# Zero pads of the expert areas: four indexed transfers from GpSimd for each half, in place of fifteen from SyncE

## The chip, the cores and the metric

The kernel runs on one core of a Trainium2 chip. The metric is the device time of one execution in microseconds (us). Engines are TensorE (PE in the rows), VectorE (DVE), ScalarE (ACT), GpSimd (POOL) and SyncE (SP, whose own instruction queue the rows call SPq).

## The reference, cut to what matters

One block of a gated cross-attention model, for 32 sequences of 128 tokens of width 128, all in float32:

```
x = x + tanh(g_xattn) * attention(layernorm(x), ctx)      # 16 heads, 77 context rows a sequence
h = layernorm(x)
x = x + tanh(g_ffn) * (shared(h) + routed(h) + h)
shared(h) = gelu(h @ sW1 + sb1) @ sW2 + sb2               # 512 hidden
weights   = softmax(h @ gW + gb)                          # 15 experts
routed(h) = sum over the 3 best experts e of weights[e] * (gelu(h @ rW1[e] + rb1[e]) @ rW2[e] + rb2[e])   # 256 hidden
```

So each of the 4,096 tokens goes to 3 of 15 experts.

## The kernel before, in words

**Attention stage.** It goes over 32 tiles t, one sequence each, in groups of four. TensorE makes scores, their transposed form, values and projections; ScalarE the exponentials; VectorE the maxima. Behind it by two groups runs the routing: second layernorm, expert scores, the three best, and for each token and choice a row number (row_of). The tokens are cut into two halves of 16 sequences. Each half has an area in device memory, rows_by_expert (xd), with 4,096 rows for each expert. GpSimd scatters the normalised rows of the tokens there with indexed transfers, L605, 128 rows of 512 bytes each, 48 for each half. In the tile loop GpSimd issues three in each tile, each behind a wait for the exponentials of ScalarE; the last 35 go out in the expert stage, one or two for each unit.

**Tables.** When a half is routed, TensorE, VectorE and TensorE again turn the counts of the experts into a table (`table`, in four steps): which blocks of rows hold tokens. For half 0 that is in tiles 25 and 26, for half 1 in units 15 to 18. SyncE and VectorE read the table's words (L434 and others) and address with them.

**Pads.** A block has 256 rows, a unit 128 or 256 of one or two experts. The last block of an expert is not full, so the 128 rows behind the last token of each expert are overwritten with zeros. In the kernel before SyncE does that, `pad_rows`, L415 to L420: a load of a register with the row numbers of two experts (L417), and for each of 15 experts a transfer of 128 rows of 512 bytes (L420) from a tile of zeros. Half 0's go out in tiles 27 (eight) and 29 (seven); half 1's between units 18 and 29, one or two for each unit, in the loop that also loads rows (L442, L445), loads the weights of paired units (L452) and stores results (L548).

**Expert stage.** 64 units, 32 for each half, numbered from 0; three of four take a block of one expert, the fourth (a paired one) two parts of 128 rows. For each: SyncE loads rows (`load_rows`), TensorE turns them (L1556), ScalarE and VectorE split them in two parts for exactness (L829, L1095), TensorE multiplies (L1571, L1574 to L1576), ScalarE applies gelu (L851), TensorE multiplies again (L1599), VectorE adds the bias (L1125), SyncE stores the result in outs_by_block (L548). The first load of each half (unit 0, unit 32) waits for the table, for all scatters of the half, and for its pads (L427 to L430). Row loads run two units ahead of the loop and stores four behind, all in one order on SyncE; four row buffers and four result buffers are there.

**The end.** GpSimd fetches the results of each token with 96 indexed transfers (L667), 48 for each half. The first waits for all stores of half 0, the 49th for all of half 1. VectorE combines them, SyncE writes the output. TensorE does the shared expert meanwhile.

The order of every engine's work is written out by hand in its loop; semaphores tie the engines together. Lines that matter, from the expert stage of SyncE:

```
if u + 2 < NU: load_rows(u + 2)
if u % NX == 2: load_pair_w1(u // NX)
store_rows(u - NY)
if 18 <= u < 30:
    sp.wait_ge(pads_ready, 2)
    for e in range((u - 18) * E // 12, (u - 17) * E // 12): pad_rows(1, e)
```

Of the kernel before, what the change touches and what calls it, by code (L numbers as in the profile page):

```python
# [17 lines left out]
def flamingo_kernel(nc, x, ctxT, g_xattn, g_ffn, wqT, wkT, wvT, woT, w1_chunks, b1_cols, sW2, w2_experts, b2, sb2,  # L18
# [40 lines left out]
    VP = 64  # L59
    ROUTE = 8  # L60
    BACK = 14
    TABLE = 6
    PIECES = -(-NCH // 4)
    TABLE_AT = HALF * GB + 9
# [15 lines left out]
    with ExitStack() as ctx:  # L80
# [34 lines left out]
        slot_iota = con[:, at:at + SLOTS]  # L115
        unit_iota = con[:, at + SLOTS:at + SLOTS + NT]
        spare_words = con[0:1, at + SLOTS + NT:at + SLOTS + NT + 3]
        after_r = sb("after_r", [P, P], F32R)
        ones_r = sb("ones_r", [P, P], F32R)
        ident_sb = sb("ident_sb", [P, P])  # L120
# [2 lines left out]
        gelu_probe = sb("gelu_probe", [P, 2])  # L123
        gates = sb("gates", [P, 2])
        tanh_g = sb("tanh_g", [P, 2])
        zeros = sb("zeros", [P, 4 * D])

        stats1 = sb("stats1", [P, GB, 6])
        stats2 = sb("stats2", [P, 2 * GB, 6])
# [34 lines left out]
        block_at = sb("block_at", [P, SLOTS])  # L164
        unit_at = sb("unit_at", [P, NT])
        block_words = sb("block_words", [1, 2 * NW, 3], I32)
        pad_count = sb("pad_count", [1, EP])
        pad_pair = sb("pad_pair", [1, EP], I32)
        moved = sb("moved", [P, 2, 3, E])
        where, past = (m.rearrange("p (t k e) -> p t k e", k=K, e=E) for m in (x2T[:, 0:GB * HALF // 2 * K * E],  # L170
                                                                              oT[:].rearrange("p u t -> p (u t)")[:, 0:GB * HALF // 2 * K * E]))
# [59 lines left out]
        q_sent = sem("q_sent")  # L231
        k_sent = sem("k_sent")
        pads_ready = sem("pads_ready")
        pads_counted = sem("pads_counted")

        zeroed = sem("zeroed")
        v_zeroed = sem("v_zeroed")
# [115 lines left out]
        def _(sp):  # L353
# [56 lines left out]
                    sp.wait_ge(w1_ready, p - 1)  # L410
                sp.dma_start(w_raw[:, p % 2, 0:ends - p * 4, :], w1_chunks[:, p * 4:ends, :]).then_inc(w_raw_in[p % 2], 16)

            pad_words = {}

            def pad_rows(h, e):  # L415
                if e % 2 == 0:
                    pad_words[h, e // 2] = sp.value_load(pad_pair[0:1, h * EP // 2 + e // 2:h * EP // 2 + e // 2 + 1], min_val=0, max_val=(1 << 24) - 1)  # L417
                word = pad_words[h, e // 2]
                count = word % AREA if e % 2 == 0 else word // AREA
                sp.dma_start(xd[h][bass.ds(count + e * AREA, P), :], zeros[:, 0:D]).then_inc(pads_in[h], 16)  # L420

            words, unit_pairs, experts = {}, {}, {}

            def load_rows(u):
                half, v = divmod(u, NB)
                if v == 0:
                    sp.wait_ge(table_ready, TABLE * (half + 1))  # L427
                    sp.wait_ge(scattered[half], HALF * GB * K * 16)
                    sp.wait_ge(pads_in[half], E * 16)
                    sp.wait_ge(spare_in, 2 * 16)  # L430
                if u == 0:
                    sp.wait_ge(w1_ready, PIECES)
                if v % NX == 0:
                    _, (words[u // NX], pairs, experts[u // NX]) = nc.values_load_multi_w_load_instructions(  # L434
                        block_words[0:1, u // NX, :], engines=[mybir.EngineType.SP], min_val=0, max_val=(1 << 24) - 1, skip_runtime_bounds_check_because=WORD_BOUND)
                    unit_pairs[u // NX] = nc.s_assert_within(pairs, 0, (1 << 18) - 1, skip_runtime_bounds_check_because=PAIR_BOUND)
                if u >= NX:
                    sp.wait_ge(turned, u - NX + 1)
                if not paired(u):
                    word = words[u // NX]  # L440
                    code = word % 256 if v % NX == 0 else word // (1 << 8) % 256 if v % NX == 1 else word // (1 << 16)
                    sp.dma_start(x_rows[u % NX], xd[half][bass.ds(code * BLK, BLK), :].rearrange("(p c) d -> p c d", c=BC)).then_inc(rows_in[u % NX], 16)  # L442
                    return
                for code, i in ((unit_pairs[u // NX] % 512, 0), (unit_pairs[u // NX] // 512, 1)):
                    sp.dma_start(x_rows[PAIRED][:, i, :], xd[half][bass.ds(code * P, P), :]).then_inc(rows_in[PAIRED], 16)  # L445
# [67 lines left out]
            for t in range(B):  # L513
                g, o = divmod(t, GB)
                if t >= 1:
                    sp.wait_ge(s_done, t * HG)
                if (t - 2) % 3 == 0 and 2 <= (t - 2) // 3 + 1 < PIECES:
                    load_w1((t - 2) // 3 + 1)
                if o == 0 and 1 <= g < NG - 1:
                    load_k(g + 1, 0, 12)  # L520
                    load_q(g + 1)
                if o == 1 and g + 4 < NG:
                    load_x(g + 4)
                if o == 1 and g + 3 < NG:
                    load_ctx(g + 3)
                if o == 2 and g + 2 < NG:
                    send_q(g + 2)
                if o == 3 and g + 2 < NG:
                    send_k(g + 2)
                if 25 <= t < 28:  # L530
                    load_w2(t - 25)
                if t == 27 or t == 29:
                    sp.wait_ge(pads_ready, 1)
                    for e in range(EP // 2) if t == 27 else range(EP // 2, E):
                        pad_rows(0, e)

            for u in range(NX):
                load_rows(u)
# [11 lines left out]
            for u in range(NX, NU):  # L550
                if u == NX:
                    load_rows(u)
                    load_rows(u + 1)
                if u + 2 < NU:
                    load_rows(u + 2)
                if u % NX == 2:
                    load_pair_w1(u // NX)
                store_rows(u - NY)
                if 18 <= u < 30:
                    sp.wait_ge(pads_ready, 2)  # L560
                    for e in range((u - 18) * E // 12, (u - 17) * E // 12):
                        pad_rows(1, e)
            for u in range(NU - NY, NU):
                store_rows(u)

# [8 lines left out]
        @block.gpsimd  # L574
        def _(pool):
            pool.memset(half_pow[:], -0.5)
            pool.memset(pad_count[:], 0.0)
            pool.memset(zeros[:], 0.0).then_inc(zeroed, 1)
            pool.memset(chosen[:].bitcast(F32), 0.0)
            pool.memset(ones_r[:].bitcast(F32), 1.0).then_inc(zeroed, 1)  # L580
# [19 lines left out]
            def scatter(r, first, end):  # L600
                half = r // HALF
                if first == 0:
                    pool.wait_ge(rows_placed, r + 1)
                for m in range(first, end):
                    nc.gpsimd.indirect_dma_start(xd[half][:, :], bass.IndirectOffsetOnAxis(ap=row_of[:, r, m:m + 1], axis=0),  # L605
                                                 xn2_all[:, r * GB + m // K, :], None).then_inc(scattered[half], 16)

            pool.memset(k_heads[:, 0, 0:2].bitcast(F32), 0.0).then_inc(k_zeroed, 1)
            pow1(0)
# [22 lines left out]
            for t in range(B):  # L632
                g, o = divmod(t, GB)
                r = g - 2
                if t == 0:
                    pow1(2)
                if o == 3 and g + 3 < NG:
                    pow1(g + 3)
                if o == 2 and g >= 1:
                    pow2(g - 1)  # L640
                s = r if o == 3 else r - 1
                if s >= 0:
                    m = (o + 1) % GB * K
                    pool.wait_ge(exp_done, t * HG + 1)
                    scatter(s, m, m + 1)
                    if t < B - 1:
                        pool.wait_ge(exp_done, t * HG + 2)
                        pool.wait_ge(max_done, (t + 1) * HG + 3)
                        scatter(s, m + 1, m + 2)
                        pool.wait_ge(exp_done, t * HG + 4)  # L650
                        scatter(s, m + 2, m + 3)
# [20 lines left out]
            while given < len(later):  # L672
# [3 lines left out]
                    given += 1  # L676
                if u == 1:
                    pow2(NG - 1)
                u += 1
            given = 0  # L680
            for u in range(NB + 1, NU):
# [223 lines left out]
        def _(dve):  # L905
# [149 lines left out]
            def table(h, step):  # L1055
                ps = table_ps
                if step == 0:
                    dve.wait_ge(counted, h + 1)
                    nc.vector.tensor_tensor(pad_count[:, 0:E], ps[0:1, 16:16 + E], expert_base[0:1, :], ALU.subtract).then_inc(pads_counted, 1)
                    dve.wait_ge(pads_counted, h + 1)  # L1060
                    by_pair = pad_count[:].rearrange("a (w k) -> a w k", k=2)
                    nc.vector.scalar_tensor_tensor(pad_pair[:, h * EP // 2:(h + 1) * EP // 2], by_pair[:, :, 1], float(AREA), by_pair[:, :, 0], ALU.mult, ALU.add
                                                   ).then_inc(pads_ready, 1)
                    nc.vector.tensor_copy(counts[:], ps[0:EP, 0:2]).then_inc(counts_out, 1)
                elif step == 1:
                    dve.wait_ge(expanded, h + 1)
                    nc.vector.tensor_tensor(filled[:, 0:2], ps[:, 2:4], floors, ALU.is_gt).then_inc(filled_step, 1)
                    dve.wait_ge(filled_step, h + 1)
                    nc.vector.tensor_tensor(filled[:, 2:3], filled[:, 1:2], filled[:, 0:1], ALU.subtract).then_inc(filled_out, 1)
# [288 lines left out]
        def _(pe):  # L1358
# [145 lines left out]
            def table(h, step):  # L1504
                ps = table_ps
                if step == 0:
                    pe.wait_ge(route_step, (HALF * (h + 1) - 1) * ROUTE + 8)
                    nc.tensor.matmul(ps[0:2, 16:16 + EP], ones_r[:, 0:2], seen[:, h, :], start=True, stop=True)
                    nc.tensor.matmul(ps[0:EP, 0:2], seen[:, h, :], ones_r[:, 0:2], start=True, stop=True).then_inc(counted, 1)
                elif step == 1:  # L1510
                    pe.wait_ge(counts_out, h + 1)
# [279 lines left out]
```

## Time and profile before

| What | Value |
|---|---|
| median of 3 runs | 413.09 us (412.99 to 416.5) |
| profiled execution | 411.89 us, of which the span 410.1 us |
| busy share of the span | TensorE 88%, VectorE 69%, ScalarE 64%, GpSimd 56% |
| mean granted clock of TensorE | 0.964 |
| chain that ended last | TensorE 55%, GpSimd 11%, VectorE 8%, SyncE's queue 7%, DMA 7%, issue 7% |

The span is the time between the first and the last instruction in the profile; the profiled execution's own time is a little longer. A time in a row counts from the start of the span. A busy share is a mean over the span: the stages have different limits.

### The profile page before, as it was taken

The page shows a single profiled execution, that of the slowest core. Times are in us where ns is not written, and L with a number is a line of the kernel's source. Part 1 is how long each engine was busy: PE and PEld are TensorE (multiplying, and loading weights), DVE is VectorE, ACT ScalarE, POOL GpSimd, SP SyncE. Part 2 cuts the span into 40 slices and gives each one's busy share as a digit, 9 for nine tenths or more (in the row PEclk, how much of TensorE's full clock was granted, in tenths as well). Part 3 has the DMA queues.
Part 4 walks back from the last instruction along what each step waited for, and adds up shares of the span by engine and source line. Part 5 has one row for each costly group of instructions (what it writes and reads, how often), then busy time and mean ns, then how long its engine had stood idle before and what let it go on. Part 6 is the DMA issues. An engine that isn't in the chain of part 4 may idle for free.

```text
span 410.1 us, 11515 instructions
## 1 busy us (share of the span) xinstructions
PE 360.2 (88%) x3728; PEld 317.9 (78%) x3728; DVE 282.3 (69%) x963; ACT 261.2 (64%) x592; POOL 227.8 (56%) x245
## 2 busy tenths in 40 slices
PE   3479989999999999999999977689999989999920
PEld 1247868787878888787999977679999888999920
DVE  6366877888788888786667765527877541878762
ACT  4338888988979896779665534436665655656200
POOL 6860110166767566565477561005777777777771
PEclk9979999999999999999999999969999999999975
DMA  5658674739373548635476655366777752233331
GB/s 148 160 148 236 202 185 142 178 117 235 121 199 123 166 157 228 214 105 194 119 217 208 188 169 149 116 180 182 218 222 225 211 167 63 77 103 78 104 84 38
DMA packets 62658, 65.35 MB, mean 159 GB/s; under 512 B 9476, under 2 KB 53252, under 8 KB 62600
## 3 DMA queue, kind: packets, MB, share of 16 engines
q1 hardware_dynamic: 55880, 51.26, 43.2%
q0 software_dynamic: 6352, 13.02, 11.0%
q8 instruction: 31, 0.51, 0.5%
q10 hardware_dynamic: 368, 0.34, 0.3%
q14 instruction: 27, 0.22, 0.2%
HBM read 38.48 MB, written 25.76 MB: 157 GB/s over the span
## 4 chain that ended last, share of the span: by engine, by line
PE 55%; POOL 11%; DVE 8%; SPq 7%; issue 7%; DMA 7%; ACT 3%; POOLq 0%; DVEq 0%; ACTq 0%
PE psum L1599 10%; POOL k_heads L667 9%; PE psum L1432 8%; PE psum L1449 6%; PE psum L1412 3%; PE psum L1571 3%; DVE max_cols L952 3%; PE psum L1556 3%; POOL q_stack L667 2%; PE psum L1574 2%; PE psum L1575 2%; PE psum L1576 2%; PE psum L1379 2%; DMA q_stack<-q_split 2%; PE psum L1422 2%
## 5 line engine op out<-in xcount | busy, mean ns | idle before, releaser
L605 POOL DMA_INDIRECT rows_by_expert<-xn_all,row_of x96 | 95.3, 993 | 53.9 <-ACT probs L748 22.9
L851 ACT ACTIVATE probs<-psum,b1c 128x256 f32<-128x256 f32 (+1 forms) x160 | 58.9, 430 | 35.9 <-PE psum L1576 23.7
L748 ACT ACTIVATE probs<-psum 77x512 f32<-77x512 f32 x128 | 68.9, 589 | 3.1 <-PE psum L1432 1.7
L1599 PE MATMUL psum<-w_all,probs 128*128 x512 | 68.9, 278 | 0.3 <-ACT probs L851 0.3
L667 POOL DMA_INDIRECT k_heads<-outs_by_block,back_row x60 | 57.9, 965 | 18.3 <-issue 16.8
L1599 PEld LDWEIGHTS psum<-w_all,probs 128*128 128x128 f32 x512 | 63.7, 195 | 0.7 <-issue 0.5
L952 DVE TENSOR_REDUCE max_cols<-psum 128x4 fp32r<-128x312 f32 x128 | 55.2, 473 | 7.9 <-PE psum L1412 7.5
L1125 DVE TENSOR_TENSOR probs<-psum,probs 128x256 f32<-128x256 f32 (+1 forms) x80 | 28.2, 369 | 40.2 <-PE psum L1599 38.7
L1432 PE MATMUL psum<-q_stack,k_heads 128*77 128x128 f32 x512 | 53.4, 240 | 0.5 <-ACT q_stack L740 0.3
L1432 PEld LDWEIGHTS psum<-q_stack,k_heads 128*77 128x77 f32 x512 | 42.7, 148 | 12.6 <-issue 5.8
L667 POOL DMA_INDIRECT v_pad<-outs_by_block,back_row x24 | 23.8, 991 | 35.6 <-DMA outs_by_block<-probs 28.6
L1412 PE MATMUL psum<-k_heads,q_stack 128*128 128x312 f32 x128 | 38.4, 380 | 5.9 <-DMA q_stack<-q_split 5.5
L1449 PE MATMUL psum<-probs,v_pad 128*32 128x128 f32 x1024 | 34.6, 276 | 0.7 <-ACT probs L748 0.3
L829 ACT ACTIVATE q_parts<-psum 128x256 fp32r<-128x256 f32 x48 | 18.3, 384 | 23.4 <-PE psum L1556 22.4
L1449 PEld LDWEIGHTS psum<-probs,v_pad 128*32 128x32 f32 x1024 | 26.0, 109 | 7.2 <-issue 3.1
L1574 PE MATMUL psum<-q_parts,w_ring 128*128 128x256 f32 x96 | 31.4, 327 | 0.0
L1556 PE MATMUL psum<-ident_sb,w_raw 128*128 128x128 f32 x128 | 25.2, 280 | 6.6 <-DMA w_raw<-rows_by_expert 6.6
L1713 PEld LDWEIGHTS psum<-w_shared,probs 128*128 128x128 f32 x256 | 29.7, 192 | 0.6
L1713 PE MATMUL psum<-w_shared,probs 128*128 128x128 f32 x256 | 29.7, 275 | 0.0
L1412 PEld LDWEIGHTS psum<-k_heads,q_stack 128*128 128x128 f32 x128 | 20.8, 195 | 11.4 <-issue 8.1
L1576 PE MATMUL psum<-q_parts,w_ring 128*128 128x256 f32 x96 | 27.3, 285 | 0.0
L1575 PE MATMUL psum<-q_parts,w_ring 128*128 128x256 f32 x96 | 27.3, 284 | 0.0
(179 smaller groups left out, 755.9 us busy)
## 6 DMA issues: line engine op xcount, KB each, us to landing
outs_by_block<-probs SPq DMA_DIRECT2D x64, 128.0 KB
w_raw<-rows_by_expert SPq DMA_DIRECT2D x48, 128.0 KB
q_stack<-q_split SPq DMA_DIRECT2D x21, 256.0 KB
pair_w<-in_w_chunks SPq DMA_DIRECT2D x32, 128.0 KB
q_split<-q_parts SPq DMA_DIRECT2D x7, 512.0 KB, 3.2
k_heads<-k_split SPq DMA_DIRECT2D x90, 39.0 KB
k_split<-w_all SPq DMA_DIRECT2D x8, 312.0 KB, 2.3
x_all<-in_x SPq DMA_DIRECT2D x8, 256.0 KB, 4.9
```

What stands on the lines that cost most here:

```text
L605: nc.gpsimd.indirect_dma_start(xd[half][:, :], bass.IndirectOffsetOnAxis(ap=row_of[:, r, m:m + 1], axis=0), xn2_all[:, r * GB + m // K, :] ...
L667: nc.gpsimd.indirect_dma_start(back[j][:, k * GB + b, :], None, yd[half][:, :], bass.IndirectOffsetOnAxis(ap=back_row[:, j, b * K + k:b * ...
L748: nc.scalar.activation(probs[0:KV, n % 2, hg * 512:(hg + 1) * 512], st_ps[hg % 2][0:KV, :], ACT.Exp, scale=SCALE).then_inc(exp_done, 1)
L851: ins = nc.scalar.activation(hid[u % 2][:, c, i * size:(i + 1) * size], psum[:, 2 + c, i * size:(i + 1) * size], ACT.Gelu, bias=b1c[:, bas ...
L952: nc.vector.tensor_reduce(max_cols[:, n % 2, hg * HQ:(hg + 1) * HQ], s_ps[hg % 2][:, 0:HQ * KP].rearrange("q (h k) -> q h k", h=HQ), AX.X, ...
L1412: nc.tensor.matmul(s_ps[hg % 2][:, 0:HQ * KP].rearrange("q (h k) -> q h k", h=HQ), q_stack[:, g % 2, hg, b * S:(b + 1) * S], k_heads[:, g ...
L1432: ins = nc.tensor.matmul(st_ps[hg % 2][0:KV, hh * S:(hh + 1) * S], k_heads[:, g % 2, hg, hh, b, 0:KV], q_stack[:, g % 2, hg, b * S:(b + 1) ...
L1449: ins = nc.tensor.matmul(a_ps[c * 32:(c + 1) * 32, half * S:(half + 1) * S], v_pad[:, g % 2, at:at + 32], probs[:, n % 2, h * S:(h + 1) * ...
L1556: ins = nc.tensor.transpose(psum[:, u % 2, c * P:(c + 1) * P], x_rows[u % NX][:, c, :], ident_sb[:])
L1574: nc.tensor.matmul(ps, w1_now[u % NX][:, 0, c, :], xs_hi[u % 2], start=True, stop=False)
L1599: ins = nc.tensor.matmul(psum[:, 4 + u % 2 * 2, b * P:(b + 1) * P], hid[u % 2][:, c, b * P:(b + 1) * P], w2_all[:, bass.ds(of[b % len(of)] ...
L1713: ins = nc.tensor.matmul(psum[:, 4 + j % 2 * 2, b * P:(b + 1) * P], hid_s[j % 2][:, c, b * P:(b + 1) * P], w2_shared[:, c, :], start=c == ...
```

## The change

GpSimd writes the pads. Each half's 15 x 128 rows are cut into runs of four rows (2 KB): with 120 lanes, eight for each expert, one indexed transfer writes 120 runs, and four transfers write all. The first row of each run is a column of `pad_at`, made by VectorE in step 1 of the table: the row where an expert's lane begins, as TensorE has already spread it over the lanes, plus a constant. For half 0 one transfer goes out at the start of tiles 27 to 30, ahead of the tile's scatters (in tile 30 behind the second layernorm's power); for half 1 one after the scatters of each of units 20 to 23. The counting for the register loads goes: two VectorE operations and their handshake, one matmul for each half, a memset. The wait ahead of the first row load of a half counts 4 transfers in place of 15.

```diff
+    PAD_ROWS = 4
+    PADS = P // (BT // BLK * PAD_ROWS)
...
-            def pad_rows(h, e):
-                if e % 2 == 0:
-                    pad_words[h, e // 2] = sp.value_load(pad_pair[0:1, h * EP // 2 + e // 2:h * EP // 2 + e // 2 + 1], min_val=0, max_val=(1 << 24) - 1)
-                word = pad_words[h, e // 2]
-                count = word % AREA if e % 2 == 0 else word // AREA
-                sp.dma_start(xd[h][bass.ds(count + e * AREA, P), :], zeros[:, 0:D]).then_inc(pads_in[h], 16)
...
-                    sp.wait_ge(pads_in[half], E * 16)
+                    sp.wait_ge(pads_in[half], PADS * 16)
...
-                if t == 27 or t == 29:
-                    sp.wait_ge(pads_ready, 1)
-                    for e in range(EP // 2) if t == 27 else range(EP // 2, E):
-                        pad_rows(0, e)
...
-                if 18 <= u < 30:
-                    sp.wait_ge(pads_ready, 2)
-                    for e in range((u - 18) * E // 12, (u - 17) * E // 12):
-                        pad_rows(1, e)
...
+            def pad_rows(h, i):
+                pool.wait_ge(pads_ready, h + 1)
+                lanes = E * (BT // BLK)
+                nc.gpsimd.indirect_dma_start(xd[h][:, :], bass.IndirectOffsetOnAxis(ap=pad_at[0:lanes, h * PADS + i:h * PADS + i + 1], axis=0),
+                                             zeros[0:lanes, :], None).then_inc(pads_in[h], 16)
...
                     pow2(g - 1)
+                if TABLE_AT + 1 < t <= TABLE_AT + 1 + PADS:
+                    pad_rows(0, t - TABLE_AT - 2)
...
+                if 20 <= u < 20 + PADS:
+                    pad_rows(1, u - 20)
...
-                    nc.vector.tensor_tensor(pad_count[:, 0:E], ps[0:1, 16:16 + E], expert_base[0:1, :], ALU.subtract).then_inc(pads_counted, 1)
-                    dve.wait_ge(pads_counted, h + 1)
-                    by_pair = pad_count[:].rearrange("a (w k) -> a w k", k=2)
-                    nc.vector.scalar_tensor_tensor(pad_pair[:, h * EP // 2:(h + 1) * EP // 2], by_pair[:, :, 1], float(AREA), by_pair[:, :, 0], ALU.mult, ALU.add
-                                                   ).then_inc(pads_ready, 1)
...
+                    nc.vector.tensor_tensor(pad_at[:, h * PADS:(h + 1) * PADS], ps[:, 2:3].broadcast_to([P, PADS]), pad_steps, ALU.add).then_inc(pads_ready, 1)
...
-                    nc.tensor.matmul(ps[0:2, 16:16 + EP], ones_r[:, 0:2], seen[:, h, :], start=True, stop=True)
```

## Rows read from the trace of the kernel before

**Rows 1.** Chain of waits, 228 to 275: shares by line; start, us, what.

```profile
by line: issue 12.6%; SPq L420 12.4%; PE psum L1599 9.8%; SPq L548 8.5%; SPq L442 6.4%; SPq L417 6.1%; SPq L445 5.3%; SPq L452 4.4%; SPq L434 4.4%; PE psum L1571 4.4%; DMA w_raw<-rows_by_expert 4.0%; PE psum L1556 3.3%; DMA rows_by_expert<-
...
262.49 1.54 DMA rows_by_expert<-zeros
...
265.05 1.88 DMA w_raw<-rows_by_expert
```

**Rows 2.** Timeline of SyncE, 228 to 272: start, us, instruction, count.

```profile
228.32 0.48 SPq L548 DMA_DIRECT2D outs_by_block<-probs  x1
230.59 0.36 SPq L420 DMA_DIRECT2D rows_by_expert<-zeros  x1
...
240.07 0.36 SPq L442 DMA_DIRECT2D w_raw<-rows_by_expert  x1
...
251.60 0.35 SPq L442 DMA_DIRECT2D w_raw<-rows_by_expert  x1
```

**Rows 3.** Timeline of SyncE, 215 to 300: stores of units 10, 32, 34, 42.

```profile
220.44 0.49 SPq L548 DMA_DIRECT2D outs_by_block<-probs  x1
...
277.95 0.33 SPq L548 DMA_DIRECT2D outs_by_block<-probs  x1
...
282.90 0.42 SPq L548 DMA_DIRECT2D outs_by_block<-probs  x1
...
298.09 0.43 SPq L548 DMA_DIRECT2D outs_by_block<-probs  x1
```

**Rows 4.** Stretch 265 to 275: busy PE, PEld, DVE, ACT, POOL, PEclk, DMA, GB/s.

```profile
265.00:275.00 10.00, 6.53 (x31) 6.33 (x32) 2.23 (x7) 2.97 (x8) 0.00 (x0) 0.66 0.53 158
```

**Rows 5.** Timeline of GpSimd, 275 to 405: fetches; idle before and its releaser last.

```profile
279.73 1.00 POOL L667 DMA_INDIRECT v_pad<-outs_by_block,back_row  x1 [28.62 <-DMA outs_by_block<-probs]
...
339.94 0.94 POOL L667 DMA_INDIRECT k_heads<-outs_by_block,back_row  x1 [0.30 <-DMA outs_by_block<-probs]
...
401.00 0.94 POOL L667 DMA_INDIRECT q_stack<-outs_by_block,back_row  x1 [0.30 <-issue]
```

**Rows 6.** Lines L420 and L417: count, ns min/median/max, first and last start.

```profile
L420 SPq DMA_DIRECT2D rows_by_expert<-zeros x30: 332/344/1515, 160.4 to 262.5; - x30
...
L417 SPq TENSOR_LOAD <-pad_pair x16: 265/280/602, 159.4 to 261.7; - x16
```

**Rows 7.** Line L605, the scatters: count, ns min/median/max, first and last start.

```profile
L605 POOL DMA_INDIRECT rows_by_expert<-xn_all,row_of x96: 952/958/1697, 86.0 to 250.2; - x96
```

**Rows 8.** Landing of L621's 256 KB store, then of L667's fetches.

```profile
DMA to landing us min/median/max: 4.2/4.2/4.2
...
DMA to landing us min/median/max: 2.5/2.6/3.6
```

**Rows 9.** Timeline of GpSimd, 210 to 275: the first scatter that waited.

```profile
235.78 0.96 POOL L605 DMA_INDIRECT rows_by_expert<-xn_all,row_of  x1 [2.85 <-DVE q_parts L1095]
```

**Rows 10.** Timeline of SyncE, 140 to 200: row loads, pair weights, first store.

```profile
181.13 1.62 SPq L442 DMA_DIRECT2D w_raw<-rows_by_expert  x3
...
185.05 0.96 SPq L452 DMA_DIRECT2D pair_w<-in_w_chunks  x2
...
198.19 0.33 SPq L548 DMA_DIRECT2D outs_by_block<-probs  x1
```

**Rows 11.** Timeline of TensorE, 178 to 202: units 0 and 1 are turned.

```profile
191.12 0.60 PE L1556 MATMUL psum<-ident_sb,w_raw 128*128 128x128 f32 x4
```

**Rows 12.** Timeline of GpSimd, 150 to 210: first scatters of tiles 27 to 30.

```profile
170.62 0.96 POOL L605 DMA_INDIRECT rows_by_expert<-xn_all,row_of  x1 [1.91 <-ACT probs L748]
...
175.28 0.96 POOL L605 DMA_INDIRECT rows_by_expert<-xn_all,row_of  x1 [1.18 <-ACT probs L748]
...
180.21 0.96 POOL L605 DMA_INDIRECT rows_by_expert<-xn_all,row_of  x1 [1.46 <-ACT probs L748]
...
185.44 1.09 POOL L605 DMA_INDIRECT rows_by_expert<-xn_all,row_of  x1 [0.20 <-issue]
```

**Rows 13.** DMA issues by line: KB each, median us to landing.

```profile
probs<-in_b SPq DMA_DIRECT2D x1, 960.0 KB, 4.7
```

More of the change, by code:

```diff
@@ L117, in flamingo_kernel @@
         spare_words = con[0:1, at + SLOTS + NT:at + SLOTS + NT + 3]
+        pad_steps = con[:, at + SLOTS + NT + 3:at + SLOTS + NT + 3 + PADS]
         after_r = sb("after_r", [P, P], F32R)
@@ L125, in flamingo_kernel @@
         tanh_g = sb("tanh_g", [P, 2])
-        zeros = sb("zeros", [P, 4 * D])
+        zeros = sb("zeros", [P, PAD_ROWS * D])
         stats1 = sb("stats1", [P, GB, 6])
@@ L166, in flamingo_kernel @@
         block_words = sb("block_words", [1, 2 * NW, 3], I32)
-        pad_count = sb("pad_count", [1, EP])
-        pad_pair = sb("pad_pair", [1, EP], I32)
+        pad_at = sb("pad_at", [P, 2 * PADS], I32)
         moved = sb("moved", [P, 2, 3, E])
@@ L233, in flamingo_kernel @@
         pads_ready = sem("pads_ready")
-        pads_counted = sem("pads_counted")
         zeroed = sem("zeroed")
@@ L411, in load_w1 @@
                 sp.dma_start(w_raw[:, p % 2, 0:ends - p * 4, :], w1_chunks[:, p * 4:ends, :]).then_inc(w_raw_in[p % 2], 16)
-            pad_words = {}
-            def pad_rows(h, e):
-                if e % 2 == 0:
-                    pad_words[h, e // 2] = sp.value_load(pad_pair[0:1, h * EP // 2 + e // 2:h * EP // 2 + e // 2 + 1], min_val=0, max_val=(1 << 24) - 1)
-                word = pad_words[h, e // 2]
-                count = word % AREA if e % 2 == 0 else word // AREA
-                sp.dma_start(xd[h][bass.ds(count + e * AREA, P), :], zeros[:, 0:D]).then_inc(pads_in[h], 16)
             words, unit_pairs, experts = {}, {}, {}
@@ L576, in _ @@
             pool.memset(half_pow[:], -0.5)
-            pool.memset(pad_count[:], 0.0)
             pool.memset(zeros[:], 0.0).then_inc(zeroed, 1)
@@ L1775 @@
     lines = np.broadcast_to(np.concatenate([iota, iota * area]), (P, 2 * experts))
+    pad_rows = 4
+    steps = P // per
+    pad_steps = rows[:, None] % per * steps + np.arange(0, steps, pad_rows)[None]
     of = rows[:, None] // per
     counted = [size * (of < iota[None]), -size * (of <= iota[None]), size * (of == iota[None]), -P * (of < iota[None])]
-    data["consts"] = np.concatenate([after, expert_rows, lines] + counted + [floors, vals, np.broadcast_to(slots, (P, len(slots)))], axis=1).astype(np.float32)
+    data["consts"] = np.concatenate([after, expert_rows, lines] + counted + [floors, vals, np.broadcast_to(slots, (P, len(slots))), pad_steps], axis=1).astype(np.float32)
     nc = bacc.Bacc("TRN2", target_bir_lowering=False, num_devices=1)
```

## The prediction

> **What bounds the kernel now.** The busy shares on the page hide it, since TensorE is called busy almost throughout, so I read the chain of waits first, by stretch. In most of the expert stage it runs through TensorE. In one stretch, 228 to 275 us, it runs through SyncE's queue: the pads' transfers (L420) and the loads of their row numbers (L417) are 18.5% of that chain, and stores, row loads and weight loads, all issued by the same queue, come behind them [rows 1]. The next view is SyncE's own order of time. The 15th store of a unit goes out at 228.32, the first pad of half 1 at 230.59; from then on a round of four units takes 251.60 - 240.07 = 11.5 us [rows 2]. After the pads a round takes (298.09 - 282.90) / 2 = 7.6 us, and just ahead of them 228.32 - 220.44 = 7.9 [rows 3]. So with pads in its queue SyncE is slower than TensorE. It ends in a hard wait: the last pad lands 1.54 after its issue at 262.49, only then does the row load of unit 32 go out, at 265.05, and it takes 1.88 [rows 1]. TensorE, which had run dry, was granted 0.66 of its clock on average from 265 to 275 [rows 4], part of it at 1.2 GHz after this idling, against 2.4.
>
> What a shift of the units is worth is read at the end of the kernel. GpSimd fetches the 96 result blocks in one unbroken row, from 279.73 to 401.00, and the first waits 28.62 us for the last store of half 0; the fetch at 339.94 is released by the last store of half 1 without a longer gap than the usual 0.30 [rows 5]. If the 32nd store comes earlier, the row starts earlier, and so does the end; half 1's stores move with it.
>
> **The change, part by part.** *SyncE, half 1.* Fifteen pads go. Each is a transfer of 0.33 to 0.34 with its register work, and every second one a register load of 0.27 [rows 6]. Counting only these, the queue would be freed of 15 x 0.34 + 8 x 0.27 = 7.3 us, but the waits they cause are dearer, so I price the stretch by units. The 33rd store is at 277.95, 18 units behind the 15th [rows 3]. At the pace after the pads (1.90 a unit) these units take 34.2, at the pace before (7.88 / 4 = 1.97) 35.5, against 49.6 now: a gain of 15.4 or 14.1. The stretch holds table work at its start and none at its end, so I take the middle, 14.7. The drop of the clock is inside this number and is not counted again.
>
> *GpSimd, half 1.* Four indexed transfers come in at units 20 to 23, among scatters. A scatter takes 0.96 and its pitch is 0.30 more; none took over 1.70 [rows 7]. That is the nearest row by kind and by number of runs, though a pad's run is 2 KB and a scatter's 512 B; the one large store that GpSimd issues, 256 KB to the same memory, has runs of 1 KB and took 4.2 to land [rows 8]. I take 1.26 for each pad as for a scatter; the floor is that, the upper end is a cost by row, four times 0.96 plus 0.30, 4.1. At unit 20 GpSimd had caught up: at 235.78 it had waited 2.85 for VectorE [rows 9]. I keep that time, since the pads ahead of it vanish and half 0 costs about as much (below). Nine scatters and four pads follow, the last starting at 235.78 + 12 x 1.26 = 250.9 and landing, at the 2.5 to 3.6 that a fetch needs [rows 8], by 253.4 to 254.5. SyncE waits for exactly that ahead of unit 32's load; its stores and the next pair weights queue behind it. With 1.0 for reading the table words, as from 264.03 to 265.05 now [rows 1], the load goes out at 255.0. Now 12.9 pass from that load to the store (265.05 to 277.95), which would want the load at 252.3 for a store at 265.2, so 2.7 late; but those 12.9 hold matmuls at the low clock and an empty pipeline, and at the full clock it can be nothing. I take **0.7**.
>
> *Half 0.* Now SyncE issues its 15 pads early, and row loads go out at 181.13, ten us ahead of TensorE's first use at 191.12 [rows 10, 11]. That slack is what the change spends. GpSimd waits 1.91, 1.18 and 1.46 ahead of the first scatter of three tiles, room for pads of 1.26 but for some 0.4 that runs over; the second layernorm's power in tile 30, which VectorE needs, comes that much later ahead of the fourth pad, and I count it as hidden (else it is within the upper end below). The fourth pad takes the slot of the scatter at 185.44, so about 185.8 [rows 12]. It lands 2.5 to 4.2 later [rows 8]; I take 3.4, as 240 KB is nearer the 256 KB store: 189.2. By the Trainium skill, DMA: Bandwidth & Descriptors (Anatomy of one DMA), such a transfer takes about 2.0 us plus its bytes at 436 GB/s, an estimate of 2.6 here; by that the forecast would be 0.8 lower. The first load goes out 1.0 later at 190.2 and lands 1.88 later at 192.1, the second 0.6 after it: TensorE turns both units about 1.5 late. GpSimd's new wait for the row numbers costs nothing: the table's step 1 runs in tile 25, and for half 1 near unit 16, ahead of the first pads. The bias transfer follows the pair weights, 185.05 + 0.96 - 181.13 = 4.9 behind the first load [rows 10], so at 195.1; with its 4.7 [rows 13] it lands at 199.8, where the first store, now at 198.19, wants it just before 199.7. I add 0.5: **2.0** together, with 0.5 and 3.5 as ends (the landing at 2.5, and the bias in time; the landing at 4.2, and the bias later by the same 0.8).
>
> *At nothing:* two small VectorE operations and their handshake go, one addition of 4 columns comes; two tiny count matmuls go; a GpSimd memset at the start goes. They lie under the table's other steps, and without that cover they'd be tenths. The bytes written stay 960 KB a half.
>
> **Sum.** 14.7 - 2.0 - 0.7 = 12.0. The profiled execution took 411.89, so 399.9; it lies 1.2 below the median of 413.09, so the forecast is **401.1** on that median.
>
> **The rivals.** *A pad is costed row by row on GpSimd: slower.* If a run of four rows is issued as four, a pad holds GpSimd 4.1. In half 0 three pads overrun their gaps by 2.2, 2.9 and 2.6, the fourth issues 7.7 behind 185.44 (7.3 later than in the forecast) and lasts 2.8 longer, so unit 0 is late by 2.0 + 10.1. In half 1 the last scatter is late by 4 x 2.84 = 11.4 more. The sum is 14.7 - 12.1 - 12.1 = -9.5, and 411.89 + 9.5 + 1.2 = 423. It turns a loss from about 2.8 a pad (with x us over 1.26: 2.0 + 3.6x + 0.7 + 4x = 14.7). For it: every indexed transfer in the rows has runs of one row. Against it: the plain 256 KB store of GpSimd isn't dear to land, and it moves in runs of 1 KB already. 5%.
>
> *GpSimd's issue is held up.* If all pads went as the worst scatter, 1.70 and 0.30 more, x is 0.74 and 7.6 x 0.74 = 5.6 is lost: 406.7. The Trainium skill, SBUF - State Buffer (SBUF: two separate sides), says that VectorE's copies can lock GpSimd out while it writes descriptors, a transfer of 0.62 becoming 3.1. Here the median of 96 scatters beside such copies is 0.96 and the worst 1.70 [rows 7], so the trace bears out little of it. With late landings in both halves this stands for the cases of 404 to 408. 10%.
>
> *SyncE was not the limit.* If the units 15 to 32 are slow for another reason, the time stays at 411 to 414. For it: row loads and stores wait in that stretch too. Against it: the same loads and stores run at 7.6 a round as soon as the pads are out of the queue [rows 3]. 5%.
>
> *More than forecast.* No loss in half 0 and the faster pace throughout: 14.7 - 0.5 and 0.7 more, 397 to 398; the fetches can't start before the 32nd store. Under 396: 5%.
>
> **How the numbers follow.** The forecast has 75%, spread 396 to 404 by its own ends. To reach 8 in 10 the range goes from 396 to 406.5. A change of 1% (4.1 us) is about what can be told from none. Faster than that is the forecast, the held-up case and the better one, 0.90; within 1% 0.05; slower 0.05.
>
> **What would show it.** After the change SyncE's queue has no L420 rows, its rounds between units 16 and 30 take 7.5 to 8, no granted clock of 0.66 near unit 32, and the fetches start at 266 to 269. A pad on GpSimd shows 0.95 to 1.1. TensorE's first turning of rows waits 1 to 2 us for a row load, and SyncE's longest wait ahead of unit 32 is for a scatter, not a pad. A pad over 2 us, or a first fetch after 272, would make the forecast wrong.

## The result, and the profile after

The changed kernel takes 407.56 us (median of four runs, 406.85 to 408.85) against 413.04 for the kernel before on the same chip: a ratio of 0.985, with a 95% interval of 0.981 to 0.989. It is faster by 5.5 us. Ratios here and below are estimates over all runs in the fast state, so they can differ by some 0.003 from the quotient of two medians (here 0.987). The forecast was a gain of 12.0 and 401.1; the range ended at 406.5. The profiled execution took 406.85, against 411.89 before: 5.04 less.

The page of the kernel after begins with its span and each engine's busy time, share of the span and instructions:

```profile
span 405.0 us, 11376 instructions
...
PE 360.0 (89%) x3726; PEld 317.8 (78%) x3726; DVE 281.8 (70%) x961; ACT 261.4 (65%) x592; POOL 236.6 (58%) x252
```

The busy shares show no cause, as before, so the stretches are read one by one, in the order in which they come. First the cost of the new work, from the view by line of the pads (count, shortest, median and longest in ns, first and last start), and GpSimd's timeline (start, us, instruction, in brackets the idle time before it and what ended it):

```profile
L594 POOL DMA_INDIRECT rows_by_expert<-zeros,pad_at x8: 994/1014/1115, 169.7 to 252.8; - x8
```

```profile
169.71 1.01 POOL L594 DMA_INDIRECT rows_by_expert<-zeros,pad_at  x1 [0.30 <-issue]
...
186.76 1.11 POOL L594 DMA_INDIRECT rows_by_expert<-zeros,pad_at  x1 [0.23 <-DVE max_cols L945]
...
241.07 0.96 POOL L588 DMA_INDIRECT rows_by_expert<-xn_all,row_of  x1 [2.77 <-DVE q_parts L1084]
...
256.88 0.96 POOL L588 DMA_INDIRECT rows_by_expert<-xn_all,row_of  x1 [0.30 <-issue]
...
274.15 1.41 POOL L658 DMA_INDIRECT v_pad<-outs_by_block,back_row  x1 [16.32 <-DMA outs_by_block<-probs]
...
395.68 0.94 POOL L658 DMA_INDIRECT q_stack<-outs_by_block,back_row  x1 [0.30 <-issue]
```

A pad holds GpSimd for 1.01 us at the median and 1.115 at most: it costs what a scatter costs [rows 7], although its runs are four times as long. The row of fetches starts at 274.15 rather than 279.73 [rows 5], 5.58 earlier, and its last one 5.32 earlier: what the units gain does reach the end.

Next, half 0. The chain of waits from 185 to 200 (start, us, what):

```profile
186.76 3.51 DMA rows_by_expert<-zeros,pad_at
...
190.47 0.98 SPq L426
...
192.39 2.92 DMA w_raw<-rows_by_expert
...
196.26 1.87 PE psum L1438 x32
```

TensorE's first turning of expert rows, from its timeline, and the stretches 190 to 195 and 195 to 200 (length, busy time of PE, PEld, DVE, ACT and POOL, granted clock, DMA share, GB/s):

```profile
194.59 0.55 PE L1544 MATMUL psum<-ident_sb,w_raw 128*128 128x128 f32 x2 [2.54 <-DMA w_raw<-rows_by_expert]
```

```profile
190.00:195.00 5.00, 2.30 (x17) 1.47 (x16) 2.24 (x9) 2.79 (x7) 2.38 (x3) 0.98 0.33 99
195.00:200.00 5.00, 4.79 (x52) 3.83 (x52) 2.03 (x9) 2.83 (x6) 1.91 (x2) 0.68 0.82 251
...
265.00:275.00 10.00, 10.00 (x91) 10.00 (x90) 5.73 (x17) 6.98 (x20) 0.85 (x1) 1.00 0.57 167
```

The fourth pad is issued at 186.76 and takes 3.51 to land; only then are the row numbers read and the first row load goes out. TensorE, which found its rows waiting at 191.12 before [rows 11], stands 2.54 us for them and turns them at 194.59. It is busy 2.30 of the 5 us from 190 to 195, and in the next 5 its granted clock averages 0.68: part of that is at 1.2 GHz. The last line is the stretch around unit 32, where [rows 4] had 0.66 and 6.53 us busy: there TensorE now runs full, at 1.00.

SyncE's timeline gives the stores by which the rest is measured:

```profile
191.74 2.42 SPq L434 DMA_DIRECT2D w_raw<-rows_by_expert  x3
...
203.52 0.33 SPq L536 DMA_DIRECT2D outs_by_block<-probs  x1
...
233.76 0.44 SPq L536 DMA_DIRECT2D outs_by_block<-probs  x1
...
260.24 0.33 SPq L434 DMA_DIRECT2D w_raw<-rows_by_expert  x1
260.87 0.95 SPq L444 DMA_DIRECT2D pair_w<-in_w_chunks  x2
...
271.26 0.88 SPq L536 DMA_DIRECT2D outs_by_block<-probs  x1
```

The first store is 5.33 late against [rows 10], and the 15th, at 233.76, is 5.44 late against [rows 2]. From there to the 33rd store, at 271.26, 37.50 us pass rather than 49.6 [rows 3]: 12.1 come back. 12.1 - 5.4 = 6.7 is the lead of the 33rd store; 5.6 of it is left at the first fetch, since the 32nd store, which the fetch needs, leads by 6.05 and the fetch follows it 3.93 later, before 3.46.

SyncE's waits from 248 to 263 (who waits for what: us, times, longest):

```profile
SPq L422 <- DMA rows_by_expert<-xn_all,row_of: 1.9, 1, 1.9
SPq L421 <- DMA rows_by_expert<-zeros,pad_at: 0.7, 1, 0.7
```

The gate of unit 32 now opens with the last scatter, as forecast, not with a pad.

### The profile page after: what moved, and what is told of

Its sections match the earlier page's. It is cut to its first block, busy times and chain, and to the rows that moved or that the text cites. A ratio compares the mean times of both kernels' runs of the same rounds, so it can differ in the third digit from the quotient of the medians.

```text
span 405.0 us, 11376 instructions
## 1 busy us (share of the span) xinstructions
PE 360.0 (89%) x3726; PEld 317.8 (78%) x3726; DVE 281.8 (70%) x961; ACT 261.4 (65%) x592; POOL 236.6 (58%) x252
## 4 chain that ended last, share of the span: by engine, by line
PE 62%; POOL 13%; DVE 7%; issue 7%; DMA 6%; ACT 2%; SPq 1%; POOLq 0%; DVEq 0%
PE psum L1587 13%; POOL k_heads L658 11%; PE psum L1421 8%; PE psum L1438 6%; PE psum L1401 4%; PE psum L1544 3%; PE psum L1559 3%; PE psum L1562 3%; PE psum L1564 3%; PE psum L1563 3%; DVE max_cols L945 3%; POOL q_stack L658 2%; DMA q_stack<-q_split 2%; PE psum L1411 2%; PE psum L1368 2%
## 5 line engine op out<-in xcount | busy, mean ns | idle before, releaser
L844 ACT ACTIVATE probs<-psum,b1c 128x256 f32<-128x256 f32 (+1 forms) x160 | 58.7, 430 | 32.3 <-PE psum L1564 22.4
L1587 PE MATMUL psum<-w_all,probs 128*128 x512 | 67.7, 275 | 0.3 <-ACT probs L844 0.3
L1587 PEld LDWEIGHTS psum<-w_all,probs 128*128 128x128 f32 x512 | 62.5, 192 | 0.7 <-issue 0.5
L1421 PE MATMUL psum<-q_stack,k_heads 128*77 128x128 f32 x512 | 54.4, 243 | 0.2
L1421 PEld LDWEIGHTS psum<-q_stack,k_heads 128*77 128x77 f32 x512 | 43.8, 151 | 12.3 <-issue 5.8
L1438 PE MATMUL psum<-probs,v_pad 128*32 128x128 f32 x1024 | 35.4, 280 | 0.4 <-DVE placed L1015 0.2
```

Source lines behind the costliest of these rows:

```text
L844: ins = nc.scalar.activation(hid[u % 2][:, c, i * size:(i + 1) * size], psum[:, 2 + c, i * size:(i + 1) * size], ACT.Gelu, bias=b1c[:, bas ...
L1421: ins = nc.tensor.matmul(st_ps[hg % 2][0:KV, hh * S:(hh + 1) * S], k_heads[:, g % 2, hg, hh, b, 0:KV], q_stack[:, g % 2, hg, b * S:(b + 1) ...
L1438: ins = nc.tensor.matmul(a_ps[c * 32:(c + 1) * 32, half * S:(half + 1) * S], v_pad[:, g % 2, at:at + 32], probs[:, n % 2, h * S:(h + 1) * ...
L1587: ins = nc.tensor.matmul(psum[:, 4 + u % 2 * 2, b * P:(b + 1) * P], hid[u % 2][:, c, b * P:(b + 1) * P], w2_all[:, bass.ds(of[b % len(of)] ...
```

## The experiments

All times are medians of four runs, beside runs of the kernel before on the same chip (413.59, 413.43 and 413.73 in the three groups). The kernel with half 0 one tile earlier was run on two chips, and its median moved by 1.9 us, so steps of up to some 2 us between groups are not told apart.

**Half 1 alone on GpSimd.** Half 0's pads go back to SyncE by the code of before; four GpSimd transfers go.

```
-  sp.wait_ge(pads_in[half], PADS * 16)
+  sp.wait_ge(pads_in[half], (E if half == 0 else PADS) * 16)
...
+  if t == 27 or t == 29:
+      sp.wait_ge(pairs_ready, 1)
+      for e in range(EP // 2) if t == 27 else range(EP // 2, E):
+          pad_rows_sp(0, e)
...
-  if TABLE_AT + 1 < t <= TABLE_AT + 1 + PADS:
-      pad_rows(0, t - TABLE_AT - 2)
```

> Half 0's pads are SyncE's again, as in the kernel before; half 1's stay with GpSimd. Theory A: the missing gain went in half 0, where row loads of unit 0 wait for the fourth pad; the first store of a unit, at 198.19 before and 203.52 after, comes back to about 199 and the time falls from 407.6 by 4.5 to about 403. Rival B: half 0's pads are hidden and the stretch of units 15 to 32 alone gave less than forecast: no change, 407 to 408.

Measured: 403.32, ratio 0.974 (0.968 to 0.981). It is 4.2 below the changed kernel. Its SyncE timeline, and its windows of 190 to 195 and 195 to 200:

```profile
181.41 1.62 SPq L447 DMA_DIRECT2D w_raw<-rows_by_expert  x3
...
198.54 0.33 SPq L553 DMA_DIRECT2D outs_by_block<-probs  x1
```

```profile
190.00:195.00 5.00, 4.97 (x67) 4.24 (x65) 3.73 (x17) 4.79 (x13) 1.92 (x3) 1.00 0.73 251
195.00:200.00 5.00, 4.94 (x41) 4.49 (x40) 3.45 (x18) 2.95 (x9) 0.82 (x1) 1.00 0.27 81
```

The first row load is back at 181.41 and the first store at 198.54, as in [rows 10]; TensorE stays busy and its clock at 1.00.

**Half 0 alone on GpSimd.** The mirror image: half 1's pads go back to SyncE, between units 18 and 29.

```
-  if 20 <= u < 20 + PADS:
-      pad_rows(1, u - 20)
...
+  if 18 <= u < 30:
+      sp.wait_ge(pairs_ready, 1)
+      for e in range((u - 18) * E // 12, (u - 17) * E // 12):
+          pad_rows_sp(1, e)
```

> The other half of the change alone: half 0's pads from GpSimd, half 1's from SyncE as before. Theory A: the loss of half 0 stands alone, 413 + 4.5 = about 417.5, with the first store near 203 and the slow rounds of units 16 to 30 still there. Rival B: nothing lost in half 0, 413.

Measured: 417.89, ratio 1.010 (1.003 to 1.017): by 4.3 us slower than the kernel before. Its chain, 185 to 200:

```profile
186.42 3.51 DMA rows_by_expert<-zeros,pad_at
...
192.07 2.69 DMA w_raw<-rows_by_expert
```

The two halves are separate, and two runs give the same price for half 0: 4.3 here, 4.2 between the changed kernel and the one before it. The forecast had 2.0.

**Half 0 one tile earlier.** The four pads go out in tiles 26 to 29 rather than 27 to 30; the row numbers that they need are made in tile 25.

```
-  if TABLE_AT + 1 < t <= TABLE_AT + 1 + PADS:
-      pad_rows(0, t - TABLE_AT - 2)
+  if TABLE_AT < t <= TABLE_AT + PADS:
+      pad_rows(0, t - TABLE_AT - 1)
```

> Half 0's four pads go out one tile earlier, in tiles 26 to 29 in place of 27 to 30, all else as in the change. Theory A (the landing of the fourth pad sets the first row load): it lands near 184, row loads go out by 186, TensorE does not wait for them, and the time falls to about 403 as in the run with SyncE's pads in half 0. Rival C (GpSimd is late by the pads' 5 us of issue, wherever they stand, and the second layernorm's power with it): 406 to 408, with the first store still over 202.

Measured: 404.14, ratio 0.977 (0.970 to 0.983). Its SyncE timeline:

```profile
186.06 1.57 SPq L434 DMA_DIRECT2D w_raw<-rows_by_expert  x3
...
199.45 0.33 SPq L536 DMA_DIRECT2D outs_by_block<-probs  x1
```

The row load goes out 5.68 earlier than in the changed kernel, and 3.4 us come back at the end. The pads themselves, their number and their 1.01 us on GpSimd are unchanged, so what half 0 lost was the wait for the last pad, not GpSimd's time. A second run of this kernel, on the chip of the last group:

> The run with half 0's pads one tile earlier once more, as the base for the two others on one chip: 404, within 0.7.

Measured: 402.28 (401.56 to 406.46), ratio 0.976 (0.969 to 0.982): the same ratio, but a median 1.9 lower, outside the 0.7 that were expected. The 18 units from the 15th to the 33rd store took 38.1 us in its profile (228.76 to 266.85) and 40.1 in that of the first run (229.73 to 269.83).

**Half 1's pads twice.** From the kernel just above, each pad of half 1 is written a second time, to a tensor that nobody reads, and unit 32's load waits for both.

```
-  sp.wait_ge(pads_in[half], PADS * 16)
+  sp.wait_ge(pads_in[half], PADS * 16 * (half + 1))
...
+  pad_rows(1, u - 20, pads_again)
```

> As the run with half 0's pads one tile earlier, and each of half 1's four pads is followed by a second one of the same shape into a tensor that nothing reads; unit 32's load waits for both. It adds 5.1 us to GpSimd's queue ahead of the last scatter. Theory D (the last scatter of half 1 gates SyncE at unit 32, so a pad there costs its whole issue time): 4 to 5 us over that run, about 407.5. Rival E (half 1's pads still hide under the scatters' waits): 0 to 1 over it.

Measured: 407.56, ratio 0.984 (0.978 to 0.990); 3.4 above the kernel with the pads once. SyncE's waits from 248 to 265, and TensorE's from 245 to 275:

```profile
SPq L422 <- DMA pads_again<-zeros,pad_at: 4.8, 1, 4.8
SPq L423 <- DMA rows_by_expert<-xn_all,row_of: 1.9, 1, 1.9
```

```profile
PE psum L1546 <- DMA w_raw<-rows_by_expert: 4.5, 1, 4.5
```

Four more transfers on GpSimd's queue reach the end at 3.4, less than the 4 to 5 expected but far from nothing: the last transfer of that queue is on the path that opens unit 32.

**Five scatters ahead.** From the early-half-0 kernel, GpSimd sends six of half 1's scatters in unit 1 rather than one, so its queue ends earlier by as many.

```
-  while given < len(later):
+  while given < len(later) or u < 20 + PADS:
...
-  for r, m in later[given:given + (2 if u % 3 == 2 else 1)]:
+  for r, m in later[given:given + (2 if u % 3 == 2 else 6 if u == 1 else 1)]:
```

> Half 0's pads one tile earlier as in the first such run (404.1), and GpSimd sends five more of half 1's scatters in unit 1, ahead of the layernorm's power it waits 7.4 us for; later ones keep their pace of four for three units, so the last scatter goes out some four units earlier. Theory D (the last scatter's landing gates unit 32's load and TensorE stands 2.8 us for it): its wait goes, the 18 units from the 15th to the 33rd store take 34 to 36 us in place of 40, and the time falls by 3 to 4 to 400 to 401. Rival F (something else, SyncE's loads or the row buffers, holds the units near 32): 403.5 to 404.5.

Measured: 401.15, ratio 0.969 (0.965 to 0.972). The last scatter starts at 245.37 rather than 252.82, and the 18 units take 36.9 us rather than 40.1, a little more than the 34 to 36 expected. GpSimd's timeline has the last scatter here:

```profile
245.37 0.97 POOL L588 DMA_INDIRECT rows_by_expert<-xn_all,row_of  x1 [0.30 <-DVE q_parts L1084]
```

The gate is open before SyncE comes to it. How much that is worth is not settled: against the second run of the same kernel without the five ahead the gain is 1.1 us (from 402.28), and 1.2 in the 18 units (from 38.1), rather than 3.0 and 3.2.

**The same with half 0 on SyncE.** The first experiment plus the line above.

> The same five scatters ahead, with half 0's pads left to SyncE (403.3 without them). Theory D: 400 or a little under, the best of all kernels here. Rival F: 403.

Measured: 403.45, ratio 0.974 (0.971 to 0.978): a miss, the same as without the five ahead. TensorE's waits from 228 to 275, and the stretch 245 to 255:

```profile
PE psum L1583 <- issue: 2.7, 1, 2.7
```

```profile
245.00:255.00 10.00, 7.27 (x58) 7.06 (x57) 5.50 (x16) 3.96 (x11) 2.83 (x3) 0.91 0.81 229
```

There is no wait for unit 32 left, but a new one of 2.7 us at a pair of units. "Issue" names no releaser, so SyncE's and GpSimd's timelines are read beside it: the weights of that pair go out at 247.56, and two of half 1's pads just around them.

```profile
247.56 0.95 SPq L457 DMA_DIRECT2D pair_w<-in_w_chunks  x2
```

```profile
246.15 0.99 POOL L612 DMA_INDIRECT rows_by_expert<-zeros,pad_at  x1 [0.30 <-issue]
247.44 1.00 POOL L612 DMA_INDIRECT rows_by_expert<-zeros,pad_at  x1 [0.30 <-issue]
```

**Half 1's pads spread.** If the four pads, issued in four units in a row, crowd out those weights, it should help to give them two units each. This was done on both of the last kernels:

```
-  if 20 <= u < 20 + PADS:
-      pad_rows(1, u - 20)
+  if u in (18, 20, 22, 24):
+      pad_rows(1, (u - 18) // 2)
```

> The same spreading with half 0's pads left to SyncE (403.5 without it, TensorE standing 2.7 us for pair weights at unit 27). Theory G: 400 to 401. Rival H: 403 to 404.

Measured with half 0 on SyncE: 401.68, ratio 0.973 (0.970 to 0.976). The same stretch, and the 15th and 33rd stores:

```profile
245.00:255.00 10.00, 9.87 (x86) 9.55 (x86) 7.37 (x21) 6.47 (x19) 2.95 (x3) 1.00 0.80 234
```

```profile
229.91 0.42 SPq L553 DMA_DIRECT2D outs_by_block<-probs  x1
...
265.35 0.46 SPq L553 DMA_DIRECT2D outs_by_block<-probs  x1
```

The stall is gone, TensorE is full, and the 18 units take 35.44 us. The median is 1.8 lower, but on another chip, so this is not told apart from no change. The reason given for it is not borne out, though. GpSimd's timeline:

```profile
246.48 0.99 POOL L612 DMA_INDIRECT rows_by_expert<-zeros,pad_at  x1 [0.30 <-issue]
247.78 1.00 POOL L612 DMA_INDIRECT rows_by_expert<-zeros,pad_at  x1 [0.31 <-issue]
```

The last two pads go out at nearly the same time as in the kernel with the stall, still around the pair's weights, which are issued at 247.18 and used at 251.25, 4.1 later, without a wait; in the kernel with the stall they were used 6.05 after their issue (247.56 to 253.61). What made them land later there is not settled.

> As the run with half 0's pads one tile earlier and five scatters ahead (401.2), but half 1's pads go out in units 18, 20, 22 and 24 in place of 20 to 23. Theory G (the burst of pads delays the pair weights of unit 27, for which TensorE stood 0.8 us there and 2.7 in the sister run): that wait goes and the time is 400 to 400.5. Rival H (the weights are late for another reason): 401 to 402.

Measured with half 0 early on GpSimd: 402.24, ratio 0.973 (0.970 to 0.976), no better than unspread. Its 18 units took 36.0 rather than the 36.9 of the unspread kernel, but its first rows were turned at 194.63 rather than 192.92, in a part of the program where the two are alike. The stretches 165 to 170 and 170 to 175 of its profile show why:

```profile
165.00:170.00 5.00, 4.41 (x48) 3.75 (x47) 3.67 (x19) 2.54 (x5) 3.88 (x4) 0.72 0.79 314
170.00:175.00 5.00, 5.00 (x55) 4.17 (x54) 2.08 (x6) 2.84 (x7) 2.11 (x3) 0.60 0.23 64
```

In the attention stage, ahead of everything that these edits touch, the granted clock averaged 0.72 and 0.60. The unspread kernel had 0.85 and 0.81 there, and the kernel with neither change, on the same chip, 1.00; TensorE was busy 4.41 us from 165 to 170 in all three. Why the clock fell is not known. The expected 400 to 400.5 was missed. On this one chip the median without the five ahead and without the spreading, 402.28, is no higher than the 402.24 with both, although the 18 units took 2.1 less in the profile; no gain of the two is shown in the time.

All of these kernels but two (half 0 alone on GpSimd, and half 1's pads twice) are faster than the kernel before and the changed one. Half 0 early with five scatters ahead has 0.969; half 0 left on SyncE with five ahead and the pads spread has 0.973; their intervals, 0.965 to 0.972 and 0.970 to 0.976, overlap. The simplest, half 0 left on SyncE and nothing else, has 0.974, and is not told apart from them.

## Why the prediction was wrong

The direction held, and so did the main mechanism: SyncE was the limit of units 16 to 32. The first rival in price, a pad costed row by row at 4.1, falls with the 1.01 measured. So does the held-up GpSimd, with 1.115 as the worst pad; that the time came out near its 406.7 is chance, as the loss came in other ways. The Trainium skill, SBUF - State Buffer (SBUF: two separate sides), warned of VectorE's copies locking GpSimd out. Two of the eight pads ran beside such a copy (from 246.69 and 248.51) and took 1.01 each, like the rest, so nothing of it shows here. Three terms made the 12.0, and two of them were too small.

**Half 1, 14.7: near.** With the gate and the stalls taken away the 18 units take 35.44, so the queue's relief is 49.6 - 35.4 = 14.2 (35.95, and 13.7, in the sister kernel with half 0 on GpSimd; each is one execution). The slower of the two paces, 1.97 a unit, was the right one; the middle between them was 0.5 too much.

**Half 0, 2.0: it is 4.3.** This is the step that failed most, and it exceeded its own upper end of 3.5. The forecast had the first rows turned 1.5 late and 0.5 for the bias behind them; in the profiled executions TensorE turned them 3.47 late, and another 1.86 was lost from there to the first store (194.59 to 203.52, before 191.12 to 198.19), 5.33 together. Some 0.7 of this is no part of the change: a scatter well ahead of the first pad already starts at 159.66 rather than 158.93. Along the chain: the fourth pad was issued at 186.76, not 185.8, which is mostly that 0.7. It landed after 3.51, where 3.4 was taken. The Trainium skill's estimate from DMA: Bandwidth & Descriptors (Anatomy of one DMA), 2.6, was too low here. From the landing to the first row load 1.5 passed rather than 1.0, with one read of the row numbers alone at 0.98. The rows were turned 2.85 behind the first load's issue (191.74 to 194.59), where 1.88 had been taken from a load in the middle of the units. And what followed was priced wrongly in kind: no bias was waited for (its transfer was issued at 196.60, took 5.0, and the result of the first unit, at 203.06, was released by TensorE), but TensorE came out of its idling with a granted clock of 0.68, and its attention group of 32 matmuls, begun at 196.19, took 1.94 against 1.08 in the two tiles before. The forecast had counted that effect at unit 32, where it vanished, and not at the place where it made a new wait. That half 0's wait is the cause is shown by moving the pads one tile: the clock from 195 to 200 is 1.00 again, and 3.4 of the 4.3 is back.

**The gate, 0.7: it is 2.1.** 37.50 less the 35.44 without a gate. The forecast let the last scatter start 20.6 behind the 15th store (250.9 against a store at 230.3); it started 23.1 behind it (256.88 - 233.76). The failed step is "I keep that time": the scatter that waits for VectorE was held at 235.78 although the units come later, on the ground that the pads ahead of it vanish. It moves with the units, to 241.07, 7.3 behind the 15th store as it was 7.5 before, and the pads ahead of it gave it nothing. That is 1.8; the pitch behind it, 1.32 rather than 1.26, is 0.7. Against this, the load of unit 32 needed 11.0 to its store rather than the 12.9 at the low clock, which took some of it back. The 2.1 is the price in one execution: the kernel with half 0 one tile earlier took 40.1 and 38.1 for these units in its two profiles.

**The end.** The 4.3 is from medians. In the profiled executions the loss ahead of the 15th store is 5.4, with the 0.7 that is no part of the change, and the rest adds up from there: 14.2 - 5.4 - 2.1 = 6.7, the lead of the 33rd store. Of this, 1.1 is lost between the 33rd store and the first fetch (6.7 to 5.6), which the forecast passed on whole, 0.3 along the fetches, and 0.2 behind them: 5.1, as the spans have it (410.1 to 405.0).

Of the signs named ahead, four showed: no pads in SyncE's queue, no low clock at unit 32, a pad of 1.0, SyncE waiting there for a scatter. A round of four units took 8.15 up to the 26th store (256.17 - 233.76 = 22.4 for 11 units), just over the 7.5 to 8 named. Two did not show: TensorE's first wait was 2.5, not 1 to 2, and the first fetch at 274 was behind the 272 that was named as proof against the forecast.

## What to carry to other kernels

When work moves from a saturated queue to one with room, the room is seldom the price: here 1.01 us a transfer was right, and 6.4 of the 14.2 us were lost at the two places where somebody waits for its last item. Look there first, and ask how early the last item can be sent; one tile earlier was worth more than three microseconds. A wait that makes TensorE run dry can cost more than its length: behind the 2.5 us here, 5 us ran at 0.68 of the clock.

## What the runs showed of the hardware

An indexed transfer of 120 runs of 2 KB holds GpSimd about as long as one of 128 runs of 512 B: 1.01 against 0.96. Its landing, however, was long where it counted: 3.51 at the gate of half 0. In the kernel with five scatters ahead the view of the pads' line gives the shortest, median and longest landing, of half 1's four pads (half 0's four have no landing there):

```profile
DMA to landing us min/median/max: 3.6/4.0/5.5
```

The landing of the last scatter, of 64 KB, differs much among kernels, and also between two executions of one kernel. The chains of waits of the first, third and fourth experiment:

```profile
251.90 4.47 DMA rows_by_expert<-xn_all,row_of
```

```profile
252.82 4.24 DMA rows_by_expert<-xn_all,row_of
```

```profile
257.31 2.75 DMA rows_by_expert<-xn_all,row_of
```

In these three the load of unit 32 goes out 0.96 behind the landing. By that step it is about 2.4 in the changed kernel (256.88 to 259.28), and 2.9 in the second run of the third experiment's kernel, whose GpSimd and SyncE timelines have:

```profile
251.99 0.96 POOL L588 DMA_INDIRECT rows_by_expert<-xn_all,row_of  x1 [0.30 <-issue]
```

```profile
255.81 0.33 SPq L434 DMA_DIRECT2D w_raw<-rows_by_expert  x1
```

So the same program shows 4.24 and 2.9. Against 35.4 without a gate, the gate cost 4.2 in the first experiment (39.6), 2.1 in the changed kernel, and 4.7 and about 2.6 in the two executions of the third experiment's kernel. Its cause stays open: no run here changed the traffic around that scatter alone.
